# A cross-attention and quantised feed-forward kernel: context loads first on the sync engine, a masked product in runs of 32, and one subtraction moved from GpSimd to VectorE

**Profiler page.** How to read it: one execution, slowest core, us unless ns; L and a number is a source line. 1 busy time by engine, 2 the same in 40 slices (tenths; PEclk the granted TensorE clock), 3 DMA queues, 4 the chain that set the end, 5 groups by cost and what they waited for, 6 DMA issues and landing times.

```text
span 412.2 us, 6151 instructions
## 1 busy us (share of the span) xinstructions
PE 337.1 (82%) x1410; PEld 257.6 (62%) x1410; DVE 290.9 (71%) x566; ACT 242.4 (59%) x494; POOL 265.4 (64%) x362
## 2 busy tenths in 40 slices
PE   9989977959969597496996959659597897979694
PEld 8768755737747475374774747437475675768463
DVE  4786637848688583784859858288585868885776
ACT  5266645827568283574757738268384766865533
POOL 2375555929669394593967939369494976976574
PEclk9989988997989999599898989969899699999699
DMA  7958454666746576466684656646577675652112
GB/s 258 210 150 203 152 163 116 206 167 191 214 122 209 146 212 175 97 206 167 192 238 110 208 144 204 185 110 203 151 215 206 176 207 143 210 162 71 40 47 95
DMA packets 88891, 68.86 MB, mean 167 GB/s; under 512 B 25120, under 2 KB 68384, under 8 KB 88864
## 3 DMA queue, kind: packets, MB, share of 16 engines
q1 hardware_dynamic: 81088, 54.43, 49.4%
q10 hardware_dynamic: 7776, 14.16, 10.3%
HBM read 41.42 MB, written 22.81 MB: 156 GB/s over the span
## 4 chain that ended last, share of the span: by engine, by line
POOL 43%; issue 30%; PE 7%; DMA 7%; SPq 5%; DVE 4%; ACT 2%; POOLq 1%; DVEq 0%
POOL x_in L1544 8%; POOL out_tile L1510 8%; POOL x_plus L1571 7%; POOL ct_lo L1517 4%; POOL xt_lo L1525 4%; DMA ctx_in<-in_ctx_dram 3%; POOL norm L1489 3%; POOL rstd L1556 3%; DMA x_in<-in_x_dram 3%; POOL norm L1492 2%; POOL var_eps L1553 2%; SPq L479 2%; SPq L470 1%; POOL var_eps L1477 1%; PE ps_ffn L611 1%
## 5 line engine op out<-in xcount | busy, mean ns | idle before, releaser
L1517 POOL TENSOR_TENSOR ct_lo<-ct_raw,ct_hi 128x512 fp32r<-128x512 f32 x28 | 35.9, 1283 | 93.8 <-ACT ct_hi L866 93.8
L1126 DVE STREAM_TRANSPOSE ct_raw<-ctx_in 128x512 f32<-128x512 f32 x28 | 30.7, 1096 | 73.4 <-DMA ctx_in<-in_ctx_dram 73.4
L623 PE MATMUL ps_vw<-w_hi,ct_hi 128*128 128x512 f32 x64 | 35.1, 549 | 56.3 <-POOL ct_lo L1517 56.0
L866 ACT ACTIVATE ct_hi<-ct_raw 128x512 fp32r<-128x512 f32 x28 | 17.6, 630 | 92.1 <-DVE ct_raw L1126 84.9
L623 PEld LDWEIGHTS ps_vw<-w_hi,ct_hi 128*128 128x128 f32 x64 | 16.6, 260 | 65.2 <-POOL ct_lo L1517 40.8
L623 PE MATMUL ps_scores<-ct_hi,xt_hi 128*128 128x512 f32 x124 | 54.8, 442 | 0.0
L625 PE MATMUL ps_scores<-ct_hi,xt_lo 128*128 128x512 f32 x124 | 49.4, 398 | 0.0
L624 PE MATMUL ps_scores<-ct_lo,xt_hi 128*128 128x512 f32 x124 | 49.0, 395 | 0.0
L623 PE MATMUL ps_attn<-vw_hi,pt_hi 128*128 128x512 f32 x120 | 47.0, 391 | 0.0
L625 PE MATMUL ps_attn<-vw_hi,pt_lo 128*128 128x512 f32 x120 | 46.7, 389 | 0.0
L624 PE MATMUL ps_attn<-vw_lo,pt_hi 128*128 128x512 f32 x120 | 46.7, 389 | 0.0
(11 more groups left out here) (184 smaller groups left out, 873.9 us busy)
## 6 DMA issues: line engine op xcount, KB each, us to landing
x_in<-in_x_dram SPq DMA_DIRECT2D x32, 256.0 KB, 3.6
mask_in<-in_mask_BxSxS_fk_dram SPq DMA_DIRECT2D x32, 256.0 KB, 3.8
norm_rows<-x_norm ACTq DMA_DIRECT2D x30, 256.0 KB, 3.2
x_blocks<-norm_rows SPq DMA_DIRECT2D x120, 64.0 KB, 2.1
ctx_in<-in_ctx_dram SPq DMA_DIRECT2D x56, 128.0 KB, 4.1
prob_rows<-probs SPq DMA_DIRECT2D x25, 256.0 KB, 2.2
wq_rows<-prob_rows SPq DMA_DIRECT2D x100, 64.0 KB, 3.2
out_dram<-out_tile ACTq DMA_DIRECT2D x24, 256.0 KB, 2.4
```

Of the source, the lines that this page charges most:

```text
L623: nc.tensor.matmul(bank_, lhs_hi(t), rhs_hi(t), start=(t == 0), stop=False)
L1126: nc.vector.transpose(into.rearrange("p t (a i) -> p t a i", a=QUADS), blocks.rearrange("p (a j t) -> p t a j", a=QUADS, t=NT)).then_inc(r ...
L1517: nc.gpsimd.tensor_tensor(ct_lo[:, batch_of(n), :, j * P:(j + 1) * P], ct_raw[:, slot(n, 2), :, :], ct_hi[:, batch_of(n), :, j * P:(j + 1) ...
```

**Timings so far.**

| | before |
|---|---|
| median of 3 runs (lowest to highest), us | 412.2 (411.61 to 412.21) |
| the profiled execution: its own time; span of its trace, us | 413.99; 412.2 |
| PE busy, share of the span | 337.1, 82% |
| VectorE (DVE) busy | 290.9, 71% |
| GpSimd (POOL) busy | 265.4, 64% |
| ScalarE (ACT) busy | 242.4, 59% |
| DVE masked product `probs` (L1233) | 32 of mean 1002 ns |
| ctx_in load: KB each, median us from issue to landing | 128.0, 4.1 |
| DMA share of 80 to 160 us, of 160 to 240 us, of 240 to 320 us | 0.62, 0.67, 0.60 |
| mean granted clock of TensorE in the same stretches | 0.91, 0.89, 0.91 |

**Computes.**

```python
h = layernorm(x)                                   # eps 1e-5
scores = einsum('bqd,bkd->bqk', h, ctx) / 0.72
attn = softmax(scores) * mask
x = x + (einsum('bqk,bkd->bqd', attn, ctx) + bias) @ W
h = layernorm(x)
s = max(max|h|, 1e-6) / 127                        # per row
x = x + (int8(round(h / s)) @ Wq.T) * s * wscale + ffn_bias
```

**Modification.** On the sync engine the pair of context tiles is loaded at the head of a step instead of behind the row, probability, x and mask transfers, and the transposed load of the integers moves behind it from the end of the step before. `xt_lo` is subtracted on VectorE in every step instead of on GpSimd. In the loop the masked product writes the probabilities in another order of columns, in runs of 32 instead of every fourth element, and the later transpose reads its blocks accordingly. In the head and the tail several items change place, banks and output stores among them.

```diff
             def step(base, d, row):
                 bounced = in_loop(base) or is_tile(base, d, TAIL)
+                n = d + 4
+                if n % 2 == 0 and exists(base, n) and not is_tile(base, n, PER_BATCH) \
+                        and not is_tile(base, n, PER_BATCH + 2):
+                    wait_count(sp, ct_raw_ready, base, n - 4 + 2 - PER_BATCH)
+                    load_blocks(ctx_in, ctx_flat, row + n * P, n, 2, ctx_loaded)
+                n = d - 4
+                if exists(base, n) and (in_loop(base) or base + n < BY_PE):
+                    turn_integers(base, n)
...
-                if exists(base, n) and not is_tile(base, n, 1):
+                if exists(base, n) and not is_tile(base, n, 1) and (not last_batch(base) or d == 0):
                     load_rows(base, n, row + n * P)
                 if bounced:
                     store_probs(base, d - 1, row + (d - 1) * P)
...
                     load_mask(row + n * P, slot(n, 4))
-                n = d + 4
-                if n % 2 == 0 and exists(base, n) and not is_tile(base, n, PER_BATCH) \
-                        and not is_tile(base, n, PER_BATCH + 2):
-
-                    wait_count(sp, ct_raw_ready, base, n - 4 + 2 - PER_BATCH)
-                    load_blocks(ctx_in, ctx_flat, row + n * P, n, 2, ctx_loaded)
...
                 if bounced:
                     load_probs(base, d - 1, row + (d - 1) * P)
-                n = d - 3
-                if exists(base, n) and (in_loop(base) or base + n < BY_PE):
-                    turn_integers(base, n)
...
@@ vector, a step of the loop
-                        into = into.rearrange("p (c t) -> p t c", t=NT)
-                        exps = exps.rearrange("p (t c) -> p t c", t=NT)
-                        mask_tile = mask_tile.rearrange("p (t c) -> p t c", t=NT)
+                        into = into.rearrange("p (b t j) -> p t b j", b=QUADS, t=NT)
+                        exps = exps.rearrange("p (t b j) -> p t b j", b=QUADS, t=NT)
+                        mask_tile = mask_tile.rearrange("p (t b j) -> p t b j", b=QUADS, t=NT)
...
                     masked()
                     invert_sum()
+                    split_x(base, d + 1, flat(xt_raw[:, slot(d + 1, 2), :, :]))
...
@@ gpsimd, a step of the loop
                     add_bias()
-                    split_next_x()
                     next_mean()
```

More of the change, by code:

```diff
@@ L88 @@
 BOUNCED_FROM = PER_BATCH - 1
-POOL_LO_FROM = PER_BATCH - 1
 LAST = TILES - 1
@@ L311, in xattn_ffn_kernel @@
         last_ffn_banks = [ps_attn, ps_xt]
-        last_ut_banks = [ps_ut, ps_pt]
+        last_ut_banks = [ps_pt, ps_ct]
         x_loaded = sems("x_loaded", 8)
@@ L367, in xattn_ffn_kernel @@
         pt_raw_ready = sem("pt_raw_ready")
-        xt_lo_pool_ready = sem("xt_lo_pool_ready")
         x1_squares_ready = sem("x1_squares_ready")
@@ L449, in attn_bank @@
         def attn_bank(base, n):
-            return ps_ct if is_tile(base, n, TAIL - 1) else ps_attn
+            return ps_vw if is_tile(base, n, TAIL - 1) else ps_attn
         p_blocks = flat(wq_rows[:, :, :]).bitcast(F32).rearrange("p (k d) -> p k d", k=2)
@@ L534, in turn_integers, with store_out @@
                 sp.dma_start_transpose(xq_t[:, k, :, :], x1_int[:, k, :]).then_inc(xq_t_turned[k], 16)
+            def store_out(base, n, row):
+                wait_count(sp, out_ready, base, n + 1)
+                k = slot(n, 2)
+                sp.dma_start(out_rows[bass.ds(row, P), :], out_tile[:, k, :]).then_inc(out_stored[k], 16)
             def step(base, d, row):
                 bounced = in_loop(base) or is_tile(base, d, TAIL)
+                n = d + 4
[6 more added lines that the diff above has]
+                    turn_integers(base, n)
                 n = d + 1
@@ L574, in step @@
                     load_probs(base, d - 1, row + (d - 1) * P)
-                n = d - 3
-                if exists(base, n) and (in_loop(base) or base + n < BY_PE):
-                    turn_integers(base, n)
-                n = d - 4
-                if is_tile(base, n, LAST):
+                n = d - 5
+                if is_tile(base, n + 1, LAST):
+                    store_out(base, n, row + n * P)
                     for h in range(2):
@@ L584, in step @@
                             .then_inc(last_stored, 16)
[L585 to L589, removed]
+                elif last_batch(base) and d > 0:
+                    store_out(base, n, row + n * P)
+                if last_batch(base) and d < 2:
+                    load_rows(base, d + 2, row + (d + 2) * P)
             for d in range(PER_BATCH, BODY):
@@ L699, in step @@
                     half = batch_of(d)
[L700 to L703, removed]
+                    wait_count(pe, xt_lo_ready, base, d + 1)
                     if slot(d, PER_BATCH) == 0:
@@ L713, in turn_integers @@
                     if is_tile(base, n, LAST):
-                        pe.wait_ge(xq_t_ready, base + n - BY_PE)
                         for h in range(2):
@@ L769, in attend @@
                     if is_tile(base, n, TAIL - 1):
-                        wait_count(pe, x1_squares_ready, base, n)
+                        wait_count(pe, vw_lo_ready, base, n + PER_BATCH)
                     else:
@@ L820, in step @@
                     attend(d - 2)
+                    turn_probs(d)
+                    attend(d - 1)
                     feed_forward(d - 3)
-                    turn_probs(d)
                 elif last_batch(base):
@@ L825, in step @@
                         feed_forward(d - 4)
-                    if is_tile(base, d - 1, TAIL):
-                        attend(d - 2)
                     if exists(base, d - 1):
@@ L1031, in step @@
                     split_next_x()
+                    exponentials()
                     round_integers(d - 3)
                     store_integers(d - 3)
-                    exponentials()
+                    split_bounced_probs(d - 1)
                     split_late_vw(d + 3)
+                    split_turned_probs(d)
                     centre(d - 2)
-                    split_bounced_probs(d - 1)
                     add_up_x1_squares(d - 2)
-                    split_turned_probs(d)
                     normalise(base, d + 3)
@@ L1042, in step @@
                     return
+                if is_tile(base, d - 1, TAIL):
+                    centre(d - 2)
                 if is_tile(base, d - 1, TAIL) or is_tile(base, d - 2, TAIL):
@@ L1076, in step @@
                 if is_tile(base, d - 1, TAIL):
-                    centre(d - 2)
                     add_up_x1_squares(d - 2)
@@ L1099, in step @@
                     store_rows(base, d + 3, (base + d + 3) * P)
-                if is_tile(base, d, 2):
-                    round_integers(d - 2)
-                    store_integers(d - 2)
+                if is_tile(base, d, 1):
+                    round_integers(d - 1)
+                    store_integers(d - 1)
             run_steps(act, step)
@@ L1119, in turn_x @@
                 wait_blocks(dve, x_blocks_loaded, base, n)
-                wait_count(dve, xt_lo_pool_ready, base, n - 1 - POOL_LO_FROM)
+                wait_count(dve, xt_lo_ready, base, n - 1)
                 turn_blocks(xt_raw[:, slot(n, 2), :, :], x_blocks[:, slot(n, 4), :], xt_raw_ready)
@@ L1209, in turn_probs @@
                     wait_bounced(dve, p_blocks_loaded, base, n, QUADS)
-                    turn_blocks(pt_raw[:, :, :], p_blocks[:, slot(n, 2), :], pt_raw_ready)
+                    nc.vector.transpose(pt_raw.rearrange("p t (a i) -> p t a i", a=QUADS),
+                                        p_blocks[:, slot(n, 2), :].rearrange("p (a t j) -> p t a j", a=QUADS, t=NT)) \
+                        .then_inc(pt_raw_ready, 1)
                 def split_bounced_probs(n):
@@ L1315, in finish_last @@
                                                 wscale_wide[:, half_of(h)], ALU.mult).then_inc(last_ffn_out_ready, 1)
+                    for h in range(2):
                         dve.wait_ge(last_ffn_out_ready, h + 1)
@@ L1321, in step @@
                 if is_middle(base, d):
-                    turn_ctx(base, d + 4)
                     if in_loop(base):
+                        turn_ctx(base, d + 4)
                         gains(d - 3)
@@ L1341, in step @@
                     gains(d - 3)
+                    split_x(base, d + 1, flat(xt_raw[:, slot(d + 1, 2), :, :]))
+                    highest()
                     scale_ffn(d - 4)
-                    highest()
+                    turn_probs(d - 1)
                     masked()
                     invert_sum()
+                    split_bounced_probs(d - 1)
                     residual(d - 2)
-                    turn_probs(d - 1)
                     split_vw(base, d + 3, vw_bank(base, d + 3))
+                    split_probs(d)
                     largest(d - 2)
-                    split_bounced_probs(d - 1)
-                    split_probs(d)
```

(18 more changed lines are left out.)

**Predicted.** The loop was taken as bound by the context pair's arrival; a pair of steps falling from 24.06 to 19.1 us gives 60 us over 12 pairs, head and tail unchanged: 412 - 60 = 352 us, range 341 to 372.

**Effect.** Change in run time: -15.8%.

The changed kernel takes 346.83 us (median of 4 runs, 345.1 to 348.4) against 412.13 us of the kernel before. The ratio is 0.8417, 95% interval 0.8371 to 0.8462: 65.3 us, or 16%, faster.

What follows compares the result with a forecast made beforehand.

Steps and rivals of the forecast that it cites:

- the loop waited for the context pair: Loop: VectorE idles 18.8 us in four pairs of steps for the context DMA; issued earlier, this wait should go nearly whole.
- The sum: Whole kernel: 412 us less 60 us from the loop, head and tail unchanged, gives 352 us, range 341 to 372.
- The loop was to give 60 us: Loop: 12 pairs of steps, each going from 24.06 to 19.1 us, give 60 us.
- head and tail unchanged: Head and tail: their items only change place, so their time was counted as unchanged.
- a pair of 19.1 us: Loop: a pair of steps, 24.06 us before, was put at 19.1 us after the change.
- TensorE's 18.2 us: Loop: TensorE then bounds a pair at 2 x 9.09 = 18.2 us, a gain of 5.9 us at most.
- VectorE close to it: Loop: with xt_lo taken on, VectorE comes close to TensorE's 9.1 us a step.
- 0.7 to 1.2 us for `xt_lo`: Loop, VectorE: taking on xt_lo adds some 0.7 to 1.2 us a step, judged by the like pt_lo.
- "part" of this back: Loop, VectorE: the denser masked product gives back part of the time that xt_lo adds; no size given.
- about 0.8: DMA engines: the same bytes in three quarters of the time raise their share from 0.62 to about 0.8.
- landings would lengthen: DMA loads: with the higher DMA share, landings will lengthen; no size given.
- The rival: Loop: earlier loads delay bounced probabilities, attention waits 5.5 us a pair instead of 5.1, giving 417 us; slower by over 0.2%: 0.03.

**Why the forecast was right, and where its steps missed.**

**What bound the kernel.** The forecast said that the loop waited for the context pair, which the sync engine issued too late. That is the cause of the gain, and it was tested from both sides. The kernel before with only the context load moved to the head of the sync engine's step took 352.4 us, 59.8 us less, where the full change gained 65.3; the full change with only that load put back took 405.0 us. VectorE's wait for the context fell from 5.3 us a pair of steps (63.7 us in the 12 pairs from 67 to 363 us of the kernel before) to 0.6 us in eleven pairs. What made the load late were a wait and the transfers between it and the load in the queue. The queue waited for ScalarE's integers, which ScalarE makes only after it has worked on the last context, and then issued row, probability, x and mask transfers, so that the context was issued 5.1 us behind the integers. With the load alone moved it stood behind the same wait, but 1.4 us behind the integers, and these 3.6 us a pair, with a landing of 3.2 us instead of 4.1, are most of the 4.4 us that a pair became shorter. The queue's wait for the integers fell with it, from 107.6 us over the span to 33.4 us, and to 25.2 us in the full change.

**The sum.** Forecast were 352 us with 341 to 372, measured 346.8. The sum holds by two misses that partly cancel, and that it came so close is in part luck. The loop was to give 60 us and gave 51.6, 4.3 us a pair instead of 5.0, not least because the last of the twelve pairs had no context wait before and took 19.2 us already; the head and tail were to give nothing and gave 14.1.

**The step that failed outright: head and tail unchanged.** The head became 12.1 us shorter and the tail 2.0. The head ends in the first context wait: from tile 3 to tile 4 it took 14.5 us before and 7.9 after, 8.8 with the context load alone moved. That 6.6 us was the same mechanism, and the forecast counted only the twelve pairs of the loop. Another 4.2 us were gone by tile 1 (33.7 us into the span before, 29.4 after), and their cause stays open. With only the context load moved it was 29.4 us too, and in that kernel no load had yet changed its place by then, so the load's new place is not what gave them. Some early loads of the profiled execution of before landed later (the int8 weights in 10.3 us, 7.8 after). Its other runs aren't known by stages; their median is 1.8 us below the profiled one, less than these 4.2 us. The last 1.3 us of the head and most of the tail's 2.0 came with the items moved there: with the context load alone moved the tail is 0.3 us shorter.

**The mis-sized term: a pair of 19.1 us.** It measured 19.87 where nothing disturbs it, 20.4 with the turns of the loop. The forecast named TensorE's 18.2 us, two steps of 9.09, as the floor and VectorE close to it. Behind a disturbed step TensorE's floor does show, in steps of 9.08 us. What sets an undisturbed step instead is a ring through three engines, GpSimd, ScalarE and VectorE, in which none is full. In the chain of waits after, 160 to 230 us (start, duration):

```profile
176.87 1.31 POOL out_tile L1516
178.76 0.64 ACT xt_hi L899
...
180.04 0.76 DVE x L1199 x2
180.90 0.71 DVE pt_raw L1209
182.17 0.72 ACT ps_ct L1003 x2
...
183.49 0.55 POOL rstd L1554
184.05 1.48 issue
...
186.82 1.32 POOL out_tile L1516
```

From one `out_tile` (GpSimd's sum of a tile's output) to the next are 9.95 us. ScalarE's queue stores `out_tile` before it makes `xt_hi`, so `xt_hi` waits for GpSimd; VectorE can't make `xt_lo`, now its own, before `xt_hi`, and waits 0.97 us in each step with all that follows behind it; at the end of that list stands the transpose of the context, then ScalarE's `ct_hi`, and GpSimd waits 1.5 us for that before `ct_lo` and the next `out_tile` (the 1.48 us of "issue"; the waits give it as `ct_lo` for `ct_hi`). VectorE's stretch of this ring holds the transpose of the probabilities: in the full change with the old order of columns it grew by 0.40 us and the undisturbed step from 9.93 to 10.33 us. With `xt_lo` put back on GpSimd the undisturbed steps are 9.3 us, but others grow and the kernel takes 345.8 us, not told apart from the full change: moving `xt_lo` freed an engine that did not bound the kernel, and no gain from it is shown.

**VectorE's work.** The forecast took 0.7 to 1.2 us for `xt_lo`; it measured 0.69, plus that wait of 0.97. For the masked product it expected "part" of this back. VectorE's groups by form after, 130 to 280 us (busy, mean ns, idle before):

```profile
L1109 DVE TENSOR_TENSOR pt_lo<-pt_raw,pt_hi 128x512 fp32r<-128x512 f32 x15 | 10.2, 679 | 0.0
...
L1209 DVE STREAM_TRANSPOSE pt_raw<-wq_rows 128x512 f32<-128x512 f32 x14 | 9.8, 703 | 0.5 <-DMA wq_rows<-prob_rows 0.5
L1109 DVE TENSOR_TENSOR xt_lo<-xt_raw,xt_hi 128x512 fp32r<-128x512 f32 x14 | 9.7, 694 | 11.6 <-ACT xt_hi L899 11.6
L1234 DVE TENSOR_TENSOR probs<-ps_scores,mask_in 128x512 f32<-128x512 f32 x14 | 9.6, 686 | 3.8 <-ACT ps_scores L967 3.8
```

Three operations became shorter and not one: the masked product by 0.41 us (1.10 in the loop before), the transpose of the probabilities by 0.42 us (1.12 before), and `pt_lo` by 0.48 us (1157 ns before, from 196 to 292.4 us). The order of the columns paid through the transpose: with the old order in the otherwise full change the kernel took 356.4 us, 9.6 more, of which the loop of the profiled runs shows 7.7.

**The DMAs.** The share in the middle of the loop was forecast at about 0.8 and is 0.75 to 0.84. That landings would lengthen was wrong for the loads that mattered: the context took 3.5 us (4.1 before), the probabilities' blocks 2.5 (3.2), x 3.6 and unchanged. The integers' transpose did lengthen, to 3.0 (2.5), and the mask, the row blocks and the probabilities' store by 0.1 to 0.2.

**The rival.** That the probabilities, stored to DRAM and loaded back as blocks, would wait behind the context and cost 5.5 us a pair did not come about: VectorE waited 0.5 us for them in 60 to 290 us. The queue has the time by its timeline, since what the four context issues fill (2.06 us at 165.12 us) lies where it stood waiting for the integers before.

**What to carry to other kernels.**

When an engine waits for a load, look at the queue that issues it before looking at the load: an in-order queue delays all that stands behind a wait, and here some 5 us a pair of steps, from the turned integers to the load's issue, lay behind a DMA wait of 63.7 us. Put loads whose buffer has long been free ahead of transfers that wait for fresh results. In this kernel most of the gain came from moving one load past the row, probability, x and mask transfers. And when such a wait goes, count it at every place where it stood, head included, and look for the next bound in the waits too: here it was a ring of short waits between three engines, not the busiest engine's work.

**What the runs showed of the hardware.**

**A turn of the loop costs the sync engine 3 to 4 us.** In the timeline after, the queue ended its step at 204.36 us and issued the next DMA at 208.45, with 3.64 us of it "issue", waiting for nothing that the profile shows, at the loop's back branch. The turn before took 3.49 us, one in the kernel before 2.85, and there the two pairs of steps with a turn in them took 28.4 and 28.0 us, the pairs ahead of them 24.4 and 24.7. Two DMA issues, TensorE's wait (idle time in brackets) and VectorE's:

```profile
208.45 2.12 SPq L467 DMA_DIRECT2D ctx_in<-in_ctx_dram  x4
...
210.75 1.23 SPq L531 DMA_TRANSPOSE xq_t<-x_int  x1
...
213.89 1.89 PE L799 MATMUL ps_ffn<-wq_t,xq_t 128*128 128x512 bf16 x4 [4.07 <-DMA xq_t<-x_int]
...
220.38 0.69 DVE L1222 TENSOR_REDUCE neg_max<-ps_scores 128x1 f32<-128x512 f32 x1 [3.82 <-PE ps_scores L628]
```

The integers' transpose stands behind the four context issues, so TensorE waits 4.07 us for it; that step takes 15.0 us from row maximum to row maximum instead of 9.9. The forecast had no term for it. What the queue does in these 3.64 us is not shown.

**The wait is paid again in the clock.** Stretches of the kernel after: length, busy PE, PEld, DVE, ACT and POOL, granted clock, DMA share, GB/s.

```profile
205.00:209.80 4.80, 4.35 (x18) 2.93 (x16) 3.55 (x7) 3.76 (x9) 3.87 (x4) 1.00 0.39 134
214.00:219.40 5.40, 5.40 (x13) 3.63 (x13) 1.71 (x6) 1.97 (x3) 3.71 (x3) 0.50 0.73 243
220.00:222.00 2.00, 2.00 (x10) 1.64 (x9) 1.62 (x2) 0.78 (x2) 0.00 (x0) 1.00 0.55 126
```

TensorE worked at 2.4 GHz, stood 4.07 us, and then ran at 1.2 GHz from 214.0 to 219.4 us, with 0.43 us from matmul to matmul instead of 0.23. Before, the same followed the context waits: at 197.5 to 199.8 us, 1.6 us behind a wait of 3.8, the granted clock was 0.50, and the `ps_vw` products behind such waits took 568 ns on average, where the `ps_ut` products of the other steps took 389. The mean clock of the span rose from 0.917 to 0.974.

**GpSimd and VectorE hold each other up.** In the timeline of the kernel before, first VectorE, then GpSimd:

```profile
210.39 1.65 DVE L1110 TENSOR_TENSOR pt_lo<-pt_raw,pt_hi 128x512 fp32r<-128x512 f32 x1
```

```profile
210.21 1.29 POOL L1571 TENSOR_TENSOR x_plus<-x,ffn_bias_wide 128x512 f32<-128x512 f32 x1
```

The same subtraction took 679 ns on average in the kernel after, and here it takes 1.65 us: GpSimd's sum runs until 211.50, and `pt_lo` ends 0.54 us after that, as if it had started about then. In the kernel before this holds for all 13 long ones (1.01 to 1.77 us), which end 0.54 to 0.56 us behind GpSimd's `x_plus`. In the 12 short ones `pt_lo` started first, and there `x_plus` starts within 0.01 us of its end. Its mean was 1157 ns before, 1029 with the context load alone moved, 871 with `xt_lo` put back on GpSimd, and 679 in the full change. By the Trainium skill, page "SBUF — State Buffer", section "SBUF: two separate sides", the two engines share one pair of ports as "an exclusive lock", and of a VectorE operation with two SBUF inputs and a GpSimd operation that reads SBUF the one that starts first holds it for its whole length. The trace agrees, with 1.65 against 0.68 us.

**The order of the elements sets the time of a 32 by 32 transpose.** The transpose of the probabilities' 128x512 blocks took 1100 to 1120 ns when it read every fourth element, and 703 ns when it read runs of 32 (those of the rows and the context, which still read every fourth, took 1097 and 1096 ns); the masked product took 1078 to 1098 ns writing every fourth element and 686 ns writing runs of 32.
